# One-hot chunks for the next half spread over layer 1 and both group products

## The chip, the cores and the metric

The kernel runs on one core of a Trainium2 chip. The metric is the device time of one execution in microseconds (us), as the median of several runs. Times of single steps come from one profiled execution of the kernel before.

## What is computed

A recommendation tower for 2048 samples: 26 embedding rows of 128 values for each sample, the products of all pairs of them and of each with the dense features, and three dense layers. Cut to what matters:

```python
e  = jnp.stack([tbl_f[ids[:, f]] for f in range(26)], axis=1)   # 2048 x 26 x 128
sd = jnp.einsum('bfd,bd->bf', e, dense)
ss = jnp.einsum('bfd,bgd->bfg', e, e)
z  = jnp.concatenate([dense, sd, ss[:, iu, ju]], axis=1)        # pairs above the diagonal
h  = jnp.maximum(jnp.concatenate([z, dense], axis=1) @ W1 + b1, 0)   # 512
h  = jnp.maximum(h @ W2 + b2, 0)                                # 256
y  = h @ W3                                                     # 2048 x 1
```

## The kernel before

The batch is cut into 8 halves of 256 samples (the program's word; it counts them 0 to 7), and each half into two tiles, t = 0 and t = 1. Eighteen of the 26 tables are gathered from memory by GpSimd with one indirect DMA per table and tile (line 301), 36 in a half. The other eight tables have 1000 rows each and are kept on the chip: a row is looked up by a matrix product of the table with a one-hot matrix (`look_up`, line 325). The one-hot matrix of one such table (a unit, eight units in a half) is built by VectorE in 8 chunks of 125 x 256, one comparison each (`one_hot`, line 746, the instruction is line 750). There is room for three units (`UNITS`), so units 0 to 2 of the next half, 24 chunks, are made ahead in the current half (`one_hot_ahead`, line 778); units 3 to 7 are made in the half itself as room comes free (`one_hot_again`, line 755).

TensorE sets the order of a half (`half`, line 480). After the first half it is:

1. eight lookups (`hot`, line 314), with the transposes of the previous half's pair products between them (`back`, line 386, and `pair`, line 400);
2. layer 1 of the previous half (`layer1`, line 444), four blocks of 12 matmuls, with the transposes of the gathered rows of tile 0 (`turn`, line 339) between the first three;
3. `gram(k, 0)` (line 352), the first group product: eight banks of 4 matmuls, each matmul giving the products of four samples;
4. the transposes of tile 1 with layer 2 of the previous half between them;
5. `gram(k, 1)`, the second group product, and then layer 3 of the previous half.

The results of a group product go to two banks of PSUM in turn (`dots_ps`). Each bank is emptied by VectorE (two copies, line 774) and by ScalarE (two copies, line 596); TensorE may start bank b only when both have emptied bank b - 2 (lines 362 and 363). The dots of a half are transposed at the start of the next one.

VectorE's own list is written out by hand (its `half`, line 801). The waits that matter here: `stage_next` (line 741) waits until all transposes of a tile are done and then copies the row numbers for the next gathers into place, which GpSimd waits for; `h1_lo_out` (line 788) waits for ScalarE's high part of layer 1's output; line 818 waits for the ids that the chunks compare, line 819 for all eight lookups of the half, since the chunks overwrite the units. Then comes `dots_out` (line 766), which per bank waits for TensorE, makes the two copies and then, where its last argument has an entry for the bank, the chunks named there (first chunk, count). SyncE loads the ids for units 0 to 2 of the half after next when the last chunk of unit 2 is made (line 273).

In the first half there is no previous half: layers and the transposes back are missing, TensorE waits for the gathers, and VectorE and ScalarE still split the weights into high and low parts.

Of the kernel before, what the change touches and what calls it, by code (L numbers as in the profile page):

```python
# [55 lines left out]
GB = JT // 4  # L56
# [31 lines left out]
def build(nc, ids_tiles, ids_hot, dense_t, tables, w1_dense, w1_pairs, b1, w2, b2, w3, y):  # L88
# [4 lines left out]
    with ctx:  # L93
# [85 lines left out]
        def dots_part(t, b, s):  # L179

            at = t * JT + 4 * b
            return dots[32 * s:min(32 * s + 32, PACKED), :, at:at + 4]

        def dots_bank(b, s):
            v = dots_ps[b % 2][32 * s:min(32 * s + 32, PACKED), :].rearrange("p (g c) -> p c g", g=4)
            return v[:, s * 32:s * 32 + COLS, :]
# [6 lines left out]
        TJ, NJ, FOLD = NH, len(jobs), len(jobs) - 1  # L193

        def landed(slot, through):

            return sum(32 if j < TJ else 16 for j in range(through + 1) if jobs[j][0] == slot)

        def staged(eng, j):

            slot, parts, size = jobs[j][:3]
            eng.wait_ge(s_raw[slot], landed(slot, j))
            if j == FOLD:
                eng.wait_ge(s_fold, 1)
            return raw[slot][0:parts, 0:size]
# [350 lines left out]
        def turn_copy(eng, copy, k, t, g):  # L556

            u = t * GR + g
            eng.wait_ge(turn_full, 2 * GR * k + u + 1)
            w = len(TGROUPS[g])  # L560
            v = turn_ps[u % 2][:, 0:w * 128].rearrange("d (f s j) -> d j s f", f=w, s=SPG)
            copy(rows(t, 1 + TGROUPS[g][0], w), v).then_inc(turned_v if TURNS[u] == "v" else turned_a, 1)
# [160 lines left out]
        def _(dve):  # L723
            def copy(out, in_):
                return nc.vector.tensor_copy(out, in_)  # L725

            def rest(out, full, high):

                return nc.vector.tensor_tensor(out, full, high, ALU.subtract)  # L729

            def split(j):
                data = staged(dve, j)
                dve.wait_ge(split_hi, j + 1)
                rest(jobs[j][4], data, jobs[j][3]).then_inc(split_lo, 1)

            def stage(t, tile):

                copy(index[:, t, :], ids_sb[:, bass.ds(tile, 1), :].rearrange("p a f -> p (a f)"))\
                    .then_inc(index_ready[t], 1)

            def stage_next(k, t):

                dve.wait_ge(turn_full, 2 * GR * k + GR * (t + 1))
                stage(t, 2 * k + t + 2)

            def one_hot(n, chunks=range(HOT_CH)):

                ids = ids_cast[0:HOT_K, n * HALF:(n + 1) * HALF]
                for c in chunks:
                    out = nc.vector.tensor_scalar(onehot[0:HOT_K, n % UNITS, c, :], ids, row_id[0:HOT_K, c:c + 1], None,  # L750
                                                  ALU.is_equal)
                if c == HOT_CH - 1:
                    out.then_inc(onehot_ready, 1)

            def one_hot_again(k, n):
                dve.wait_ge(hot_done, NH * k + n - UNITS + 1)
                one_hot(n)

            def dense_rows(k):
                dve.wait_ge(s_dense, 16 * (k + 1))  # L760
                for t in range(2):
                    v = dense[:, :].rearrange("d (s t j) -> d t j s", s=SPG, t=2)
                    out = copy(rows(t, 0, 1).rearrange("d j s r -> d j (s r)"), v[:, t])
                out.then_inc(dense_in, 1)

            def dots_out(k, t, between={}, ahead={}):

                for b in range(GB):
                    if b in between:
                        between[b]()  # L770
                    dve.wait_ge(dots_full, 2 * GB * k + t * GB + b + 1)
                    for s in (0, 1):
                        out = copy(dots_part(t, b, s), dots_bank(b, s))
                    out.then_inc(dots_v, 1)
                    if b in ahead:
                        one_hot_ahead(*ahead[b])

            def one_hot_ahead(first, count):

                for i in range(first, first + count):  # L780
                    one_hot(i // HOT_CH, [i % HOT_CH])

            def pair_lo(q, i):
                dve.wait_ge(pairs_hi_ready, 2 * q + i + 1)
                ps, high, low = pair_bank(i)
                rest(low, ps, high).then_inc(misc_v, 1)

            def h1_lo_out(q, i):
                dve.wait_ge(h1_hi_ready, 2 * q + i // 2 + 1)
                part = slice(i * HALF, (i + 1) * HALF)  # L790
                rest(h1_lo[:, part], h1[:, part], h1_hi[:, part]).then_inc(h1_ready, 1)

            def dense_lo_out(k):
                dve.wait_ge(dense_split_hi, k + 1)
                rest(dense_lo[:, :], dense[:, :], dense_hi[:, :]).then_inc(dense_split, 1)

            def result(q):
                misc_wait(dve, q, LAYER3)
                copy(ys[:, bass.ds(2 * q, 2)], misc_ps[LAYER3 % 2][:, 0:2]).then_inc(misc_v, 1)

            def half(k, first):
                q = None if first else k - 1
                dense_rows(k)
                for n in range(UNITS, NH):
                    one_hot_again(k, n)
                    if first:
                        split(n)
                if not first:
                    pair_lo(q, 0)
                    pair_lo(q, 1)  # L810
                if first:
                    split(TJ)
                    dve.wait_ge(s_ids, 16)
                stage_next(k, 0)
                if not first:
                    for i in range(2):
                        h1_lo_out(q, i)
                dve.wait_ge(s_cast[0], 16 * (k + 2))
                dve.wait_ge(hot_done, NH * (k + 1))
                if first:  # L820
                    split(TJ + 1)
                dots_out(k, 0, {3: lambda: split(TJ + 2)} if first else {2: lambda: h1_lo_out(q, 2), 3: lambda: h1_lo_out(q, 3)},
                         {b: (b - 4, 1) for b in range(4, GB)})
                if first:

                    dve.wait_ge(s_raw[jobs[FOLD][0]], landed(jobs[FOLD][0], FOLD))
                    v = raw[jobs[FOLD][0]]
                    nc.vector.tensor_tensor(v[:, 0:H1], v[:, 0:H1], v[:, H1:2 * H1], ALU.add).then_inc(s_fold, 1)
                for g in range(GR):
                    if TURNS[GR + g] == "v":  # L830
                        turn_copy(dve, copy, k, 1, g)
                        if g == 1:
                            one_hot_ahead(4, 4)
                            dense_lo_out(k)
                stage_next(k, 1)
                if first:
                    split(FOLD)
                    dve.wait_ge(split_lo, NJ)

                    nc.vector.memset(pairs[:, :, MERGED + CPAIRS:POS], 0.0)  # L840
                dots_out(k, 1, {}, {b: (8 + 2 * b, 2) for b in range(GB)})
                if not first:
                    result(q)

# [10 lines left out]
            for n in range(UNITS):  # L855
# [3 lines left out]
                split(n)  # L859
            dve.wait_ge(s_cast[1], 16)  # L860
            half(0, True)
            for k in range(1, NHALF):
                dve.wait_ge(s_cast[1], 16 * (k + 1))
                half(k, False)
# [81 lines left out]
```

## Time and profile before

| what | us |
|---|---|
| median of 3 runs | 420.53 |
| lowest and highest | 419.52, 424.26 |
| the profiled execution, its own time | 420.72 |
| its span, from first to last instruction | 418.4 |
| TensorE matmuls busy | 384.3 (92%) |
| VectorE busy | 295.1 (71%) |
| GpSimd busy | 276.3 (66%) |
| ScalarE busy | 194.7 (47%) |

Busy time is the time in which an engine has an instruction in work. Matmuls overlap each other, so a busy TensorE can still lose time: the start of one instruction to the start of the next tells its pace. The profiled execution is 2.3 us longer than its span, and 0.19 us above the median.

### The profile page before, as it was taken

What the parts mean: (1) busy time and instruction counts of PE and PEld (TensorE: products, weight loads), DVE (VectorE), ACT (ScalarE), POOL (GpSimd) and SP (SyncE); (2) the same over time, 40 slices, a digit from 0 to 9 for tenths busy, and PEclk for the clock granted to TensorE, in tenths of its full rate; (3) what the DMA queues carried; (4) which work ended last, traced back from release to release, by engine and by line L of the source; (5) the groups of instructions that cost most, each with busy time, mean ns of one, the idle gap of its engine ahead of it and who ended that gap; (6) DMA issues with size and microseconds to landing.
All of it is one profiled execution on the core that took longest, in us unless ns stands there. A gap on an engine that the chain in (4) does not pass through costs nothing.

```text
span 418.4 us, 8578 instructions
## 1 busy us (share of the span) xinstructions
PE 384.3 (92%) x3176; PEld 371.8 (89%) x3176; DVE 295.1 (71%) x935; ACT 194.7 (47%) x613; POOL 276.3 (66%) x295
## 2 busy tenths in 40 slices
PE   0658689999999999999999999999999999999987
PEld 0648679999899998999899998999899998999977
DVE  5996669908794479917796379926897279935763
ACT  3436434356433753456533653356432654346532
POOL 6777777777777777767777577757777577760000
PEclk9999969999999999999999999999999999999999
DMA  7984423232233123232223122331233121330010
GB/s 213 261 250 140 168 66 90 62 109 52 65 94 114 51 71 89 53 112 57 67 90 117 42 63 66 82 108 45 71 89 112 46 64 53 94 115 1 14 40 1
DMA packets 16720, 36.57 MB, mean 87 GB/s; under 512 B 6103, under 2 KB 8023, under 8 KB 16680
## 3 DMA queue, kind: packets, MB, share of 16 engines
q0 software_dynamic: 9216, 18.89, 17.1%
q1 hardware_dynamic: 7464, 17.15, 13.2%
q8 instruction: 25, 0.41, 0.4%
q14 instruction: 15, 0.12, 0.1%
HBM read 36.01 MB, written 0.01 MB: 86 GB/s over the span
## 4 chain that ended last, share of the span: by engine, by line
PE 73%; DVE 13%; POOL 8%; issue 4%; DMA 1%; ACT 0%; POOLq 0%
PE hot_ps L328 26%; PE dots_ps L367 16%; PE misc_ps L423 14%; POOL emb L301 8%; PE turn_ps L348 7%; DVE onehot L750 7%; DVE dots L725 6%; PE misc_ps L395 3%; PE misc_ps L476 1%; PE misc_ps L409 1%; PE misc_ps L417 1%; PE misc_ps L415 1%; DMA emb<-tbl,index 1%; PE hot_ps L423 1%; PE turn_ps L423 1%
## 5 line engine op out<-in xcount | busy, mean ns | idle before, releaser
L301 POOL DMA_INDIRECT emb<-tbl,index x288 | 275.5, 957 | 98.0 <-issue 84.5
L750 DVE TENSOR_SCALAR onehot<-ids_cast,row_id 125x256 fp32r<-125x256 int32 x536 | 171.6, 381 | 7.3 <-DMA ids_cast<-ids_hot 3.0
L328 PE MATMUL hot_ps<-onehot,hot_hi 125*128 125x256 f32 x512 | 130.5, 293 | 14.7 <-DVE hot_lo L729 14.7
L367 PE MATMUL dots_ps<-embT 128*122 128x104 f32 x1024 | 127.5, 277 | 8.3 <-DVE dots L725 3.2
L367 PEld LDWEIGHTS dots_ps<-embT 128*122 128x122 f32 x1024 | 118.0, 189 | 17.3 <-DVE dots L725 12.3
L328 PE MATMUL hot_ps<-onehot,hot_lo 125*128 125x256 f32 x512 | 126.1, 285 | 0.0
L328 PEld LDWEIGHTS hot_ps<-onehot,hot_hi 125*128 125x128 f32 x512 | 99.2, 194 | 15.4 <-issue 11.7
L328 PEld LDWEIGHTS hot_ps<-onehot,hot_lo 125*128 125x128 f32 x512 | 99.4, 194 | 0.0
L596 ACT ACTIVATE dots<-dots_ps 32x104 f32<-32x104 f32 (+1 forms) x256 | 63.8, 249 | 55.1 <-PE dots_ps L367 52.2
L725 DVE COPY dots<-dots_ps 32x104 f32<-32x104 f32 x256 | 65.5, 256 | 33.7 <-PE dots_ps L367 29.5
L596 ACT ACTIVATE embT<-turn_ps 128x512 f32<-128x512 f32 (+1 forms) x64 | 39.8, 656 | 26.9 <-PE turn_ps L348 26.7
L596 ACT ACTIVATE embT<-hot_ps 128x256 f32<-128x256 f32 x64 | 28.1, 520 | 50.2 <-PE hot_ps L328 50.2
L348 PE MATMUL turn_ps<-ident,emb 128*128 128x128 f32 x288 | 41.9, 284 | 7.0 <-DMA emb<-tbl,index 6.3
L348 PEld LDWEIGHTS turn_ps<-ident,emb 128*128 128x128 f32 x288 | 33.8, 146 | 9.3 <-DMA emb<-tbl,index 6.7
L725 DVE COPY index<-ids_sb 128x26 int32<-128x26 int32 x16 | 2.9, 181 | 53.2 <-PE turn_ps L348 52.7
L596 ACT ACTIVATE pairs_all<-misc_ps 64x16 f32<-64x16 f32 (+14 forms) x124 | 14.5, 215 | 29.9 <-PE misc_ps L395 29.9
L423 PE MATMUL misc_ps<-pairs_hi,w1p_hi 128*128 128x256 f32 (+1 forms) x84 | 23.7, 282 | 0.0
L423 PE MATMUL misc_ps<-pairs_lo,w1p_hi 128*128 128x256 f32 (+1 forms) x84 | 23.7, 282 | 0.0
L423 PE MATMUL misc_ps<-pairs_hi,w1p_lo 128*128 128x256 f32 (+1 forms) x84 | 23.5, 280 | 0.0
L729 DVE TENSOR_TENSOR h_lo<-h,h_hi 128x256 fp32r<-128x256 f32 x32 | 13.0, 425 | 9.5 <-ACT h_hi L596 9.0
L632 ACT ACTIVATE h<-misc_ps,b1s 128x256 f32<-128x256 f32 x28 | 11.8, 472 | 13.7 <-PE misc_ps L423 13.7
L423 PE MATMUL misc_ps<-h_hi,w_hi 128*128 128x256 f32 x56 | 17.5, 313 | 0.0
(105 smaller groups left out, 342.2 us busy)
## 6 DMA issues: line engine op xcount, KB each, us to landing
ids_cast<-ids_hot SPq DMA_DIRECT2D x9, 640.0 KB
emb<-tbl,index POOLq DMA_INDIRECT x288
ids_cast<-ids_hot SPq DMA_DIRECT2D x9, 384.0 KB, 3.7
dots<-tbl SPq DMA_DIRECT2D x3, 448.0 KB
pairs_all<-tbl SPq DMA_DIRECT2D x3, 448.0 KB
dense<-dense_t SPq DMA_DIRECT2D x9, 128.0 KB, 2.0
h<-tbl SPq DMA_DIRECT2D x2, 448.0 KB
h<-w SPq DMA_DIRECT2D x1, 512.0 KB
```

Source lines behind the costliest of these rows:

```text
L301: pool.indirect_dma_start(emb[:, t, n * D:(n + 1) * D], None, tables[table], bass.IndirectOffsetOnAxis(index[:, t, table:table + 1], 0)).t ...
L328: mm = nc.tensor.matmul(out, part[:, c * D:(c + 1) * D], onehot[0:HOT_K, unit, c, :], start=(c == 0 and part is high), stop=(c == HOT_CH - ...
L348: mm = nc.tensor.transpose(turn_ps[u % 2][:, m * 128:(m + 1) * 128], emb[:, t, n * D:(n + 1) * D], ident[:, :])
L367: mm = nc.tensor.matmul(out[:, :, 0:COLS], group.rearrange("d s r -> d (s r)")[:, 1:PACKED + 1], group[:, :, 0:COLS], start=True, stop=True)
L395: mm = nc.tensor.transpose(ps[:, m * 128:m * 128 + PACKED], dots[0:PACKED, 2 * cp:2 * cp + 2, :].rearrange("p c g -> p (c g)"), ident[0:PA ...
L409: mm = nc.tensor.transpose(ps[:, s * 128:(s + 1) * 128], pairs[:, s, 0:128], ident[:, :])
L423: mm = nc.tensor.matmul(out, w, x, start=start and n == 0, stop=stop and n == len(terms) - 1)
L596: return nc.scalar.activation(out, in_, ACT.Copy)
L632: out = nc.scalar.activation(h1[:, m * HALF:(m + 1) * HALF], misc_ps[(LAYER1 + i) % 2][:, m % 2 * HALF:(m % 2 + 1) * HALF], ACT.Relu, bias ...
L725: return nc.vector.tensor_copy(out, in_)
L729: return nc.vector.tensor_tensor(out, full, high, ALU.subtract)
L750: out = nc.vector.tensor_scalar(onehot[0:HOT_K, n % UNITS, c, :], ids, row_id[0:HOT_K, c:c + 1], None, ALU.is_equal)
```

## The change

The 24 chunks made ahead are given other places in VectorE's list; their number, their operands and all other work stay.

| place, halves 1 to 7 | before | after |
|---|---|---|
| ahead of `stage_next(k, 0)`, in layer 1 | none | 0 to 7 |
| after `h1_lo_out` 0 and 1, ahead of gram 0 | none | 8 to 11 |
| gram 0, banks 4 to 7, one after each bank | 0 to 3 | 12 to 15 |
| between the copies of tile 1's transposes | 4 to 7 | 16 to 19 |
| gram 1 | two after each of 8 banks | one after banks 1, 3, 5, 7 |

In half 0: gram 0 keeps its four, twelve instead of four stand between the copies of tile 1's transposes, and one instead of two after each bank of gram 1. The waits of lines 818 and 819 now stand ahead of the first eight chunks, and so ahead of `stage_next(k, 0)` and `h1_lo_out`.

```diff
                 if first:
                     split(TJ)
                     dve.wait_ge(s_ids, 16)
-                stage_next(k, 0)
-                if not first:
-                    for i in range(2):
-                        h1_lo_out(q, i)
+                    stage_next(k, 0)
                 dve.wait_ge(s_cast[0], 16 * (k + 2))
                 dve.wait_ge(hot_done, NH * (k + 1))
                 if first:
                     split(TJ + 1)
-                dots_out(k, 0, {3: lambda: split(TJ + 2)} if first else {2: lambda: h1_lo_out(q, 2), 3: lambda: h1_lo_out(q, 3)},
-                         {b: (b - 4, 1) for b in range(4, GB)})
+                    dots_out(k, 0, {3: lambda: split(TJ + 2)}, {b: (b - 4, 1) for b in range(4, GB)})
+                else:
+                    one_hot_ahead(0, 8)
+                    stage_next(k, 0)
+                    for i in range(2):
+                        h1_lo_out(q, i)
+                    one_hot_ahead(8, 4)
+                    dots_out(k, 0, {2: lambda: h1_lo_out(q, 2), 3: lambda: h1_lo_out(q, 3)},
+                             {b: (8 + b, 1) for b in range(4, GB)})
...
                         if g == 1:
-                            one_hot_ahead(4, 4)
+                            one_hot_ahead(*((4, 12) if first else (16, 4)))
                             dense_lo_out(k)
...
-                dots_out(k, 1, {}, {b: (8 + 2 * b, 2) for b in range(GB)})
+                dots_out(k, 1, {}, {b: (16 + b, 1) for b in range(GB)} if first else {b: (20 + b // 2, 1) for b in range(1, GB, 2)})
```

## Rows read from the trace of the kernel before

**Rows 1.** The page: busy time, share of the span and instructions of each engine.
```profile
PE 384.3 (92%) x3176; PEld 371.8 (89%) x3176; DVE 295.1 (71%) x935; ACT 194.7 (47%) x613; POOL 276.3 (66%) x295
```

**Rows 2.** TensorE's waits: total us, times, longest us.
```profile
PE dots_ps L367 <- DVE dots L725: 3.2, 15, 0.9
```

**Rows 3.** Group product instructions in the windows of gram 1: half 0, 1, 7; all eight.
```profile
57.00:67.20 10.20, 9.53 (x64) 8.88 (x64) 0.83 0.23 62
105.45:114.20 8.75, 8.11 (x64) 7.25 (x64) 1.00 0.21 54
...
392.25:400.76 8.51, 8.11 (x64) 7.24 (x64) 1.00 0.01 2
sum 70.95, PE 66.33 PEld 59.60; mean PE 8.29 PEld 7.45
```

**Rows 4.** The same view for gram 0 of half 3.
```profile
188.61:196.01 7.40, 7.30 (x64) 7.08 (x64) 1.00 0.21 54
```

**Rows 5.** VectorE's timeline in gram 1 of half 3: start, us, then the work.
```profile
202.14 0.52 DVE L725 COPY dots<-dots_ps 32x104 f32<-32x104 f32 x2 [1.74 <-PE dots_ps L367]
202.70 0.62 DVE L750 TENSOR_SCALAR onehot<-ids_cast,row_id 125x256 fp32r<-125x256 int32 x2
203.33 0.53 DVE L725 COPY dots<-dots_ps 32x104 f32<-32x104 f32 x2
...
212.06 0.16 DVE L725 COPY ys<-misc_ps 128x2 f32<-128x2 f32 x1
```

**Rows 6.** The chain that ended last, a bank of half 3 and half 4's last lookups.
```profile
201.27 0.85 PE dots_ps L367 x8
...
223.14 5.76 PE hot_ps L328 x48
```

**Rows 7.** VectorE's timeline in half 4: own one-hots, then the layer 1 stretch.
```profile
212.83 12.34 DVE L750 TENSOR_SCALAR onehot<-ids_cast,row_id 125x256 fp32r<-125x256 int32 x40 [0.20 <-PE hot_ps L328]
...
233.76 0.18 DVE L725 COPY index<-ids_sb 128x26 int32<-128x26 int32 x1 [7.66 <-PE turn_ps L348]
235.21 0.76 DVE L729 TENSOR_TENSOR h_lo<-h,h_hi 128x256 fp32r<-128x256 f32 x2 [1.27 <-ACT h_hi L596]
237.55 0.53 DVE L725 COPY dots<-dots_ps 32x104 f32<-32x104 f32 x2 [1.58 <-PE dots_ps L367]
...
242.76 0.51 DVE L750 TENSOR_SCALAR onehot<-ids_cast,row_id 125x256 fp32r<-125x256 int32 x1
```

**Rows 8.** GpSimd's timeline, the first gather of half 5.
```profile
234.71 0.94 POOL L301 DMA_INDIRECT emb<-tbl,index  x1 [2.93 <-DVE index L725]
```

**Rows 9.** TensorE's timeline at the end.
```profile
403.24 1.02 PE L395 MATMUL misc_ps<-ident,dots 122*128 122x122 f32 x8 [1.51 <-DVE ys L725]
```

**Rows 10.** VectorE's timeline in half 0, between the transposes of tile 1.
```profile
54.18 1.27 DVE L750 TENSOR_SCALAR onehot<-ids_cast,row_id 125x256 fp32r<-125x256 int32 x4
...
55.91 0.71 DVE L725 COPY embT<-turn_ps 128x512 f32<-128x512 f32 x1
```

**Rows 11.** TensorE's timeline in half 0.
```profile
30.37 1.97 PE L348 MATMUL turn_ps<-ident,emb 128*128 128x128 f32 x8 [3.58 <-DMA emb<-tbl,index]
...
52.44 1.09 PE L348 MATMUL turn_ps<-ident,emb 128*128 128x128 f32 x8 [2.71 <-DMA emb<-tbl,index]
...
57.05 5.37 PE L367 MATMUL dots_ps<-embT 128*122 128x104 f32 x32 [0.52 <-DVE embT L725]
```

**Rows 12.** Windows in half 0: busy us of PE, PEld, DVE, ACT, POOL; then the granted clock.
```profile
33.00:34.00 1.00, 1.00 (x9) 1.00 (x9) 1.00 (x5) 0.12 (x1) 0.70 (x1) 0.87 0.23 61
...
55.00:60.00 5.00, 4.48 (x21) 3.74 (x20) 3.31 (x11) 2.13 (x5) 3.78 (x5) 0.50 0.27 78
...
60.00:61.00 1.00, 1.00 (x9) 1.00 (x8) 0.51 (x3) 0.30 (x2) 0.69 (x2) 0.72 0.04 12
```

**Rows 13.** ScalarE's timeline: the first two banks of gram 1 in half 0.
```profile
59.04 0.51 ACT L596 ACTIVATE dots<-dots_ps 32x104 f32<-32x104 f32 x2 [1.57 <-PE dots_ps L367]
60.69 0.51 ACT L596 ACTIVATE dots<-dots_ps 32x104 f32<-32x104 f32 x2 [1.14 <-PE dots_ps L367]
```

## The prediction

> **What bounds the kernel now.** I read the table of engines first: TensorE is busy for 384 of 418 us, the next engine for 295 [rows 1]. So the question is where TensorE loses time inside its own list. Its waits name VectorE's copies of the dots only 15 times with 3.2 us in all [rows 2]. That looks small, but matmuls overlap and a slowed stream hides its gaps, so I compared the same work in two places by its window. Both group products of a half have 64 instruction records. Gram 0 takes 7.40 us [rows 4], gram 1 takes 8.5 to 8.75 us in each of halves 1 to 7, and 10.20 us in half 0, where the mean clock is 0.83 [rows 3]. At its own pace a bank takes TensorE 0.85 us [rows 6], eight banks 6.8 us. VectorE's timeline says why gram 1 is slower: two copies (0.53 us) and two chunks (0.62 us), so the copies of one bank start 1.19 us after those of the bank before [rows 5]. With two PSUM banks TensorE cannot run ahead of that for long. In gram 1 VectorE sets the pace; everywhere else in halves 1 to 7 I take TensorE as the limit.
>
> **Gram 1 of halves 1 to 7.** Before, the seven windows hold 70.95 - 10.20 = 60.75 us [rows 3]. After, banks 1, 3, 5, 7 carry one chunk and the others none. By the pieces of rows 5, VectorE needs 0.53 + 0.04 = 0.57 us for a bank without a chunk and 0.57 + 0.31 = 0.88 us for one with a chunk, 0.73 us on average, below TensorE's 0.85 us; the 0.03 us by which the longer one overruns is made up in the next bank. What is late next is TensorE itself. The two ends for a gram 1 are 6.8 us, TensorE's own pace, and 7.40 us, gram 0's, whose last four banks carry a chunk each. I take 6.95 us, near the first, since here only every other bank carries one: 7 x 6.95 = 48.65 us, **a gain of 12.1 us** (bounds 8.95 and 13.15).
>
> **The eight chunks in layer 1.** In half 4 the lookups end at 223.14 + 5.76 = 228.90 us [rows 6], and VectorE waits 7.66 us for the transposes of tile 0 before it copies the row numbers at 233.76 us [rows 7]. The moved wait for the lookups is thus over at 228.9 us. The wait for the ids costs nothing: that load is issued at the end of gram 1 of the half before, about 212 us [rows 5], 17 us earlier. Forty chunks in a row took 12.34 us, 0.31 us each, and the longest single one shown is 0.51 us [rows 7]. So eight end at 228.9 + 2.5 = 231.4 us, at worst at 233.0 us, still ahead of 233.76 us. Behind the moved waits stand the copy of the row numbers, for which GpSimd waits, and the low parts of layer 1's output, for which TensorE's layer 2 waits; neither becomes late. I count nothing. If the cover went, GpSimd would be next: its first gather of half 5 comes after 2.93 us of idle time [rows 8]. A half becomes about 1.75 us shorter, so this idle time shrinks to 1.2 us and the gathers still do not set the pace.
>
> **The four chunks ahead of gram 0.** The low parts end at 235.21 + 0.76 = 235.97 us and the first copy of gram 0 starts at 237.55 us, after 1.58 us of waiting [rows 7]. Four chunks take 1.24 us, at worst 2.04 us. I count nothing; the bad end is 0.5 us in each of seven halves, 3.5 us. In gram 0 and between the copies of tile 1's transposes the number of chunks is as before: nothing. SyncE's next load of ids follows the last chunk of unit 2, which stays behind bank 7.
>
> **The end.** TensorE idles 1.51 us at 403.24 us for VectorE's copy of ys [rows 9], which comes late because VectorE leaves gram 1 some 2 us behind TensorE. After the change VectorE is behind by one copy pair and one chunk, about 0.9 us, and layer 3 covers most of that. I take **0.8 us gained** (bounds 0 and 1.2).
>
> **Half 0.** Here the change costs. Eight more chunks stand ahead of the copy of tile 1's transposes at 55.91 us [rows 10], for which gram 1 waits [rows 11]. At 0.31 us that is 2.5 us; the copy would end at 56.62 + 2.5 = 59.1 us and gram 1 start at 59.15 instead of 57.05 us, 2.1 us later. TensorE's idle time there grows from 0.52 to about 2.6 us, near the 2.71 us after which [rows 11] the granted clock was 0.50 from 55 to 60 us, the 1.2 GHz level [rows 12]. At that level two banks start 60.69 - 59.04 = 1.65 us apart [rows 13]. When does the clock rise? At 0.72 in the slice from 60 to 61 us it rose at 60.6 us, 8.2 us after TensorE had begun again at 52.44 us with short breaks; earlier, it began at 30.37 us without breaks and rose at 33.3 us (0.87 in that slice), 2.9 us later [rows 11, 12]. I take 5 us from 59.15: three banks at 1.65 and five at 0.925 us (7.40 / 8, one chunk per bank as in gram 0's second part) end at 59.15 + 4.95 + 4.6 = 68.7 us, against 67.20 us before: **a loss of 1.5 us**. If the clock rises at 60.6 us as before, the loss is 0; at 8.2 us after the start it is 3.0 us.
>
> The Trainium skill, "TensorE: Matmul & The Clock Gate", section "HAM oscillation — how this bites in real kernels", says that waits between groups of matmuls throttle the array again and each group then starts cold. The trace agrees at 52.44 us. By that rule, read at its harshest, the whole gram 1 of half 0 would run cold; that is the second rival below.
>
> **Sum.** 12.1 + 0.8 - 1.5 = 11.4 us gained. Against the profiled execution, 420.72 us (span 418.4 and 2.3 us around it), that is **409.3 us**. The profiled execution lies 0.2 us above the median of the runs, 420.53 us; I leave that aside.
>
> **Rivals.**
> 1. Gram 1 takes gram 0's 7.40 us, because handing a bank over costs more than the sums show. For it: gram 0 does not reach 6.8 us either. Against: gram 0 also carries two low parts between its banks. Gain 8.95 + 0.5 - 1.5 = 7.95: 412.8 us.
> 2. In half 0 the clock stays at the low level for all of gram 1. It ends at 59.15 + 8 x 1.65 = 72.35 us, 5.15 us late: 420.72 - 12.9 + 5.15 = 413.0 us. For it: the idle time grows fivefold. Against: without breaks it took 2.9 us to rise.
> 3. Chunks in the layer 1 stretch last 0.51 us each and the four ahead of gram 0 delay it by 0.5 us in seven halves: 409.3 + 3.5 = 412.8 us. For it: single chunks did take that long. Against: forty in a row took 0.31 us each beside the same gathers.
> 4. The change does not do what it says: gram 1's pace is TensorE's own there and stays 8.7 us; only half 0's loss is left: about 422 us. For it: the waits named are only 3.2 us. Against: gram 0 runs the same 64 records in 7.40 us.
> 5. Slower: the gap in half 0 leaves the clock low beyond gram 1, into half 1. At half the rate each us of work costs one more. The gram alone takes 5.15 of the 12.9 us; 7.75 us of the following lookups at the low level (15.5 us, until 88 us) eat the rest, and that is the point from which it decides. If all lookups of half 1 (18 us) ran so, the time would be 420.72 - 12.9 + 5.15 + 18 = 431 us. For it: a gap of this size did lower the clock. Against: in the trace it rose again at 60.6 us and is 1.00 in the windows of the later halves [rows 3, 12].
>
> **How the numbers follow.** The forecast has 0.58, rival 1 0.20, rival 2 0.08, rival 3 0.05, rival 4 0.05, rival 5 0.04. A run of this kernel tells about 1% (4.2 us) from no change, so faster is below 416.3 us: the forecast and rivals 1 to 3, 0.91; same is rival 4, 0.05; slower is rival 5, 0.04. The forecast's own range joins its bounds: with gram 1 at 6.8 us, the end at 1.2 us and no loss in half 0 it is 406.4 us, with gram 1 at 7.1 us and a loss of 3.0 us it is 411.9 us. Rivals 1 to 3 lie near 413 us; the range ends at 414.5 us to take them in, and begins at 406.
>
> **What would show it.** Right: windows of gram 1 near 7 us in halves 1 to 7, gram 0 still 7.40 us, eight chunks in one row behind the lookups and the copy of row numbers still waiting for the transposes behind them, four chunks ending by the first copy of gram 0, GpSimd's idle time per half down to about 1.2 us, TensorE's idle time at the end near 0.7 us, and in half 0 a gap of 2.6 us ahead of gram 1. Wrong: gram 1 above 7.4 us, gram 0 longer than before, GpSimd without idle time and TensorE waiting for gathers, or the granted clock low beyond 70 us.

## The result

The changed kernel takes 409.27 us (median of 4 runs, 408.15 to 410.24) against 420.02 us for the kernel before in the same job. The ratio is 0.972, with a 95% interval of 0.965 to 0.980. The profiled execution took 408.98 us with a span of 406.9 us, 11.5 us less than before. The forecast was 409.3 us, its range 406 to 414.5 us. The eleven runs of the kernel before in the first job of experiments go from 418.5 us at a mean granted clock of 0.996 to 423.6 us at 0.980, so a difference of 2 us between two single profiles can come from the runs alone.

### The profile page after: what moved, and what is told of

It is laid out like the page before. It is cut to its first block, busy times and chain, and to the rows that moved or that the text cites. A ratio compares the mean times of both kernels' runs of the same rounds, so it can differ in the third digit from the quotient of the medians.

```text
span 406.9 us, 8578 instructions
## 1 busy us (share of the span) xinstructions
PE 375.2 (92%) x3176; PEld 369.7 (91%) x3176; DVE 294.3 (72%) x935; ACT 194.6 (48%) x613; POOL 275.3 (68%) x295
## 3 DMA queue, kind: packets, MB, share of 16 engines
q1 hardware_dynamic: 7464, 17.15, 13.7%
## 4 chain that ended last, share of the span: by engine, by line
PE 88%; POOL 4%; DVE 3%; issue 3%; DMA 2%; ACT 0%; POOLq 0%; DVEq 0%
PE hot_ps L328 28%; PE dots_ps L367 28%; PE misc_ps L423 15%; PE turn_ps L348 8%; POOL emb L301 4%; PE misc_ps L395 3%; PE misc_ps L476 1%; DMA emb<-tbl,index 1%; DVE onehot L750 1%; PE misc_ps L409 1%; PE misc_ps L417 1%; PE misc_ps L415 1%; PE hot_ps L423 1%; PE turn_ps L423 1%; PE dots_ps L423 1%
## 5 line engine op out<-in xcount | busy, mean ns | idle before, releaser
L328 PE MATMUL hot_ps<-onehot,hot_lo 125*128 125x256 f32 x512 | 127.5, 287 | 0.0
L367 PE MATMUL dots_ps<-embT 128*122 128x104 f32 x1024 | 119.2, 274 | 8.5 <-DVE embT L725 3.7
L367 PEld LDWEIGHTS dots_ps<-embT 128*122 128x122 f32 x1024 | 116.1, 189 | 10.9 <-issue 5.1
L328 PEld LDWEIGHTS hot_ps<-onehot,hot_lo 125*128 125x128 f32 x512 | 100.5, 196 | 0.0
L348 PE MATMUL turn_ps<-ident,emb 128*128 128x128 f32 x288 | 39.9, 274 | 3.5 <-DMA emb<-tbl,index 2.2
L348 PEld LDWEIGHTS turn_ps<-ident,emb 128*128 128x128 f32 x288 | 32.4, 141 | 5.6 <-ACT embT L596 2.4
L632 ACT ACTIVATE h<-misc_ps,b1s 128x256 f32<-128x256 f32 x28 | 11.8, 472 | 13.7 <-PE misc_ps L423 13.7
L423 PEld LDWEIGHTS misc_ps<-pairs_hi,w1p_lo 128*128 128x128 f32 (+1 forms) x84 | 16.0, 190 | 0.0
```

Source lines behind the costliest of these rows:

```text
L328: mm = nc.tensor.matmul(out, part[:, c * D:(c + 1) * D], onehot[0:HOT_K, unit, c, :], start=(c == 0 and part is high), stop=(c == HOT_CH - ...
L348: mm = nc.tensor.transpose(turn_ps[u % 2][:, m * 128:(m + 1) * 128], emb[:, t, n * D:(n + 1) * D], ident[:, :])
L367: mm = nc.tensor.matmul(out[:, :, 0:COLS], group.rearrange("d s r -> d (s r)")[:, 1:PACKED + 1], group[:, :, 0:COLS], start=True, stop=True)
L423: mm = nc.tensor.matmul(out, w, x, start=start and n == 0, stop=stop and n == len(terms) - 1)
L632: out = nc.scalar.activation(h1[:, m * HALF:(m + 1) * HALF], misc_ps[(LAYER1 + i) % 2][:, m % 2 * HALF:(m % 2 + 1) * HALF], ACT.Relu, bias ...
```

## The profile after

The page's table of engines answers to [rows 1]. TensorE loses 9 us of busy time although it runs the same instructions, 8.1 us of it in the windows of gram 1 (66.33 us in [rows 3], 58.19 us below): the same 64 records counted as 8.11 us of work before and as 7.00 to 7.16 us in halves 1 to 7 now, so time lost inside the stream had been counted as busy.

```profile
PE 375.2 (92%) x3176; PEld 369.7 (91%) x3176; DVE 294.3 (72%) x935; ACT 194.6 (48%) x613; POOL 275.3 (68%) x295
```

The group product instructions in the windows of gram 1, for halves 0, 1, 4 and 7 and all eight (window, length, busy time of TensorE's matmuls and weight loads, granted clock, DMA), answer to [rows 3]:

```profile
59.17:67.91 8.74, 8.73 (x64) 8.73 (x64) 0.80 0.26 68
106.17:113.33 7.16, 7.16 (x64) 7.00 (x64) 1.00 0.19 52
...
244.94:251.94 7.00, 7.00 (x64) 6.98 (x64) 1.00 0.22 57
...
383.19:390.19 7.00, 7.00 (x64) 6.98 (x64) 1.00 0.02 4
sum 58.20, PE 58.19 PEld 57.64; mean PE 7.27 PEld 7.21
```

Halves 1 to 7 hold 58.20 - 8.74 = 49.46 us instead of 60.75 us: 11.3 us gained. Halves 1 to 3 need 7.16 us, halves 4 to 7 need 7.00 us; when the same kernel ran again, all seven needed 7.00 us (below). Gram 0 is unchanged (half 3, as [rows 4]):

```profile
186.18:193.58 7.40, 7.28 (x64) 7.08 (x64) 1.00 0.20 50
```

VectorE's timeline in the layer 1 stretch of half 4 answers to [rows 7]:

```profile
225.04 2.41 DVE L750 TENSOR_SCALAR onehot<-ids_cast,row_id 125x256 fp32r<-125x256 int32 x8 [2.91 <-PE hot_ps L328]
229.79 0.18 DVE L725 COPY index<-ids_sb 128x26 int32<-128x26 int32 x1 [2.34 <-PE turn_ps L348]
...
231.91 1.38 DVE L750 TENSOR_SCALAR onehot<-ids_cast,row_id 125x256 fp32r<-125x256 int32 x4
233.48 0.53 DVE L725 COPY dots<-dots_ps 32x104 f32<-32x104 f32 x2 [0.18 <-PE dots_ps L367]
```

The former wait of 7.66 us is now a wait for the lookups, eight chunks, and still 2.34 us of waiting for the transposes, so the row numbers are not late. The former 1.58 us ahead of gram 0 holds four chunks and 0.18 us of rest.

At the end TensorE waits 0.58 us for the copy of ys, not 1.51 [rows 9]. GpSimd still waits for row numbers, 1.36 us instead of the 2.93 of [rows 8], from half 6's gathers on:

```profile
391.74 1.03 PE L395 MATMUL misc_ps<-ident,dots 122*128 122x122 f32 x8 [0.58 <-DVE ys L725]
```

```profile
276.83 0.94 POOL L301 DMA_INDIRECT emb<-tbl,index  x1 [1.36 <-DVE index L725]
```

Half 0 answers to [rows 10 to 12]. VectorE's timeline, TensorE's, and the windows (the granted clock is the third number from the end):

```profile
54.50 3.67 DVE L750 TENSOR_SCALAR onehot<-ids_cast,row_id 125x256 fp32r<-125x256 int32 x12
...
58.43 0.69 DVE L725 COPY embT<-turn_ps 128x512 f32<-128x512 f32 x1
```

```profile
51.88 1.04 PE L348 MATMUL turn_ps<-ident,emb 128*128 128x128 f32 x8
...
59.17 8.95 PE L367 MATMUL dots_ps<-embT 128*122 128x104 f32 x64 [3.65 <-DVE embT L725]
```

```profile
58.00:59.00 1.00, 0.00 (x0) 0.00 (x0) 1.00 (x3) 0.00 (x0) 0.79 (x1) 1.00 0.25 66
59.00:60.00 1.00, 0.82 (x5) 0.83 (x5) 0.91 (x4) 0.00 (x0) 0.91 (x1) 0.67 0.38 64
60.00:61.00 1.00, 1.00 (x6) 1.00 (x6) 0.00 (x0) 0.00 (x0) 0.69 (x2) 0.50 0.63 199
...
62.00:63.00 1.00, 1.00 (x8) 1.00 (x8) 0.27 (x2) 0.27 (x2) 0.69 (x2) 0.62 0.23 57
```

TensorE stands still for 3.65 us while VectorE makes twelve chunks; then the clock falls to 0.50, the 1.2 GHz level, and is back at 62.8 us. Lookups of half 1 begin at 67.91 us, 0.71 us later than before. 11.3 + 0.9 - 0.7 = 11.5 us is the whole difference of the spans.

## The experiments

Three questions were open: what half 0 costs, what floor gram 1 has now, and why gram 0 stays at 7.40 us. The first four kernels ran in one job (kernel before: 420.42 us), the last four in another on another chip (421.20 us).

| kernel | median us | ratio to before | 95% interval |
|---|---|---|---|
| half 0 as before | 407.01 | 0.968 | 0.964 to 0.973 |
| no chunk in gram 1 | 408.91 | 0.973 | 0.969 to 0.976 |
| eight in gram 1, none in gram 0 | 411.25 | 0.978 | 0.973 to 0.982 |
| four more ahead of gram 0 | 412.88 | 0.982 | 0.978 to 0.987 |
| changed kernel again | 410.60 | 0.975 | 0.971 to 0.979 |
| high part in two | 408.11 | 0.969 | 0.965 to 0.973 |
| half 0 spread | 406.74 | 0.966 | 0.962 to 0.970 |
| all three | 406.56 | 0.964 | 0.960 to 0.969 |

**Half 0 as before.**

```diff
-    one_hot_ahead(*((4, 12) if first else (16, 4)))
+    one_hot_ahead(*((4, 4) if first else (16, 4)))
-    dots_out(k, 1, {}, {b: (16 + b, 1) for b in range(GB)} if first else ...)
+    dots_out(k, 1, {}, {b: (8 + 2 * b, 2) for b in range(GB)} if first else ...)
```

> The changed kernel, with half 0's places put back as they were before the change: four chunks between the copies of tile 1's transposes and two after each bank of gram 1. Theory (the change costs in half 0, because eight more chunks stand ahead of a copy that gram 1 waits for): the idle time of TensorE ahead of gram 1 in half 0 falls from 3.65 to about 0.5 us, gram 1 of half 0 takes about 10 us again instead of 8.74 us, and the time is 0.7 to 1.5 us below the changed kernel's 409.3 us, so about 408.2 us. Rival (half 0 gains as much in gram 1 as it loses ahead of it): 409.3 us, or up to 1 us more.

It is 2.3 us below the changed kernel's first median, more than expected. TensorE's timeline and the window of gram 1 in half 0 say why:

```profile
52.12 1.09 PE L348 MATMUL turn_ps<-ident,emb 128*128 128x128 f32 x8 [0.68 <-DMA emb<-tbl,index]
...
56.21 5.19 PE L367 MATMUL dots_ps<-embT 128*122 128x104 f32 x40 [0.71 <-DVE embT L725]
```

```profile
56.21:64.93 8.72, 8.13 (x64) 7.28 (x64) 1.00 0.26 69
```

The gap is 0.71 us, as expected, but gram 1 takes 8.72 us, not 10: in this run TensorE waited only 0.68 us for tile 1's gathers (2.71 us in the kernel before [rows 11]) and the clock stayed at 1.00. Sixteen chunks at full clock cost gram 1 8.7 us here as in the later halves before.

**No chunk in gram 1.**

```diff
-    one_hot_ahead(0, 8)
+    one_hot_ahead(0, 12)
-    one_hot_ahead(8, 4)
+    one_hot_ahead(12, 4)
...
-    ... if first else {b: (20 + b // 2, 1) for b in range(1, GB, 2)})
+    ... if first else {})
```

> The changed kernel, with no chunk in gram 1 of halves 1 to 7: its four go to the row ahead of the copy of row numbers in layer 1 (12 there). Theory (TensorE's own pace of 0.85 us a bank is the floor of gram 1, and the layer 1 stretch has 2.3 us of room left): gram 1 takes 6.85 to 7.0 us in all seven halves instead of 7.15 or 7.00, the copy of row numbers still waits for the transposes (1.1 us instead of 2.3), and the time is 408 to 409.3 us. Rival (the handover of a bank between the engines, not the chunks, holds gram 1 above TensorE's pace, or the longer row delays the gathers): no windows below 7.0 us, or TensorE waiting for gathers, 409.3 us or more.

Gram 1 takes 7.00 us in every half, shown for half 1 in its window:

```profile
106.05:113.05 7.00, 7.00 (x64) 6.98 (x64) 1.00 0.40 109
```

So 7.00 us is the least that gram 1 showed, and four chunks cost it nothing in halves 4 to 7 of the first profile, 0.16 us in halves 1 to 3, and nothing in any half when the changed kernel ran again. The copy of row numbers in half 4 still waits 0.86 us behind its twelve chunks. The time, 408.91 us, lies within the noise of the changed kernel's.

**Eight in gram 1, none in gram 0.**

```diff
-    {b: (8 + b, 1) for b in range(4, GB)})
+    {})
-    one_hot_ahead(*((4, 12) if first else (16, 4)))
+    one_hot_ahead(*((4, 12) if first else (12, 4)))
-    ... if first else {b: (20 + b // 2, 1) for b in range(1, GB, 2)})
+    ... if first else {b: (16 + b, 1) for b in range(GB)})
```

> The changed kernel, with one chunk after each of the eight banks of gram 1 in halves 1 to 7 and none in gram 0. Theory (VectorE's time per bank decides: 0.88 to 0.93 us with a chunk against TensorE's 0.85): gram 1 grows from about 7.07 to 7.3 to 7.4 us and gram 0 shrinks from 7.40 to 7.0 to 7.2 us, the two cancel and the time is within 1 us of 409.3 us. Rival (gram 0's 7.40 us comes from the low parts and the handover, not from its chunks): gram 0 stays at 7.40 us, gram 1 goes to 7.4 us and the time is about 411.5 us.

The theory fell for gram 0. The windows of gram 0 in half 1 and of gram 1 in half 4:

```profile
94.60:102.00 7.40, 7.28 (x64) 7.08 (x64) 1.00 0.20 53
...
246.19:253.38 7.19, 7.19 (x64) 7.17 (x64) 1.00 0.22 57
```

Without any chunk gram 0 still takes 7.40 us, and eight chunks cost gram 1 only 0.17 to 0.3 us. With the other kernels this makes a row: none, four, eight and sixteen chunks in gram 1 go with 7.00, 7.00 to 7.16, 7.17 to 7.30 and 8.5 to 8.75 us. The time, 411.25 us, is near the rival's, but for another reason. From the first lookup of half 1 to the end this profile takes 340.2 us, the two of the changed kernel 339.0 and 338.5 us. So 1.2 to 1.7 us are gram 1 and the end; the other 0.9 us between this profile and the first of the changed kernel lie in half 0 (first lookup of half 1 at 68.82 and 67.91 us), where the code is the same. ScalarE's timeline at the start of gram 0 in half 4 gives another candidate:

```profile
235.32 0.63 ACT L596 ACTIVATE h_hi<-h 128x512 fp32r<-128x512 f32 x1
235.97 1.08 ACT L596 ACTIVATE dots<-dots_ps 32x104 f32<-32x104 f32 x4
```

ScalarE makes a high part of layer 1's output for 0.63 us before it empties bank 1.

**Four more ahead of gram 0.**

```diff
-    one_hot_ahead(8, 4)
+    one_hot_ahead(8, 8)
...
-    ... if first else {b: (20 + b // 2, 1) for b in range(1, GB, 2)})
+    ... if first else {})
```

> As the kernel without chunks in gram 1, but its four moved chunks stand in the row ahead of gram 0 (eight there instead of four), where VectorE has 0.18 us of room left, and not in the layer 1 row. Theory (the room ahead of gram 0 is what hides the four chunks of the change): VectorE's first copy of gram 0 comes 4 x 0.31 - 0.18 = 1.06 us later in each of seven halves, gram 0 takes 8.2 to 8.5 us and the time is 6 to 7.5 us above that of the kernel without chunks in gram 1, about 415 us. Rival (two banks of PSUM take up most of a late start): gram 0 grows by 0.5 us or less and the time is at most 412 us.

The windows of gram 0 in halves 1, 4 and 7, and VectorE's row ahead of gram 0 in halves 4 and 7:

```profile
94.83:102.74 7.91, 7.28 (x64) 7.05 (x64) 1.00 0.19 50
234.62:242.65 8.03, 7.28 (x64) 7.06 (x64) 1.00 0.22 56
374.78:382.35 7.57, 7.28 (x64) 7.05 (x64) 1.00 0.01 3
```

```profile
234.10 2.63 DVE L750 TENSOR_SCALAR onehot<-ids_cast,row_id 125x256 fp32r<-125x256 int32 x8
...
374.25 2.19 DVE L750 TENSOR_SCALAR onehot<-ids_cast,row_id 125x256 fp32r<-125x256 int32 x8
```

Gram 0 grew by 0.5 to 0.6 us in six halves and by 0.17 us in the last, and the time is 4.0 us above the kernel without chunks in gram 1. The room ahead of gram 0 is indeed used up by the change's four chunks, but a first copy that is 1 us late (2.03 us after the start of gram 0 in half 4, 1.04 us in the kernel without chunks in gram 1) costs only half of that. Against gram 1's 7.00 us the whole microsecond is there (8.03 us); 0.40 us of it were lost before, to another cause, which a later experiment looks for. Both numbers lie between the two theories.

**The changed kernel again**, unaltered.

> The changed kernel unaltered, beside the three below. Theory: 409 to 410 us, 0.970 to 0.976 of the kernel before. In half 0 it shows TensorE idle for 2.5 to 3.7 us ahead of gram 1, and the granted clock at 0.50 for part of gram 1, as in its first profile; if the profile shows no low clock there, the loss in half 0 is the delay alone, about 2.5 us.

410.60 us, 0.975: the first ratio again. TensorE's timeline in half 0, and the windows of gram 1 in halves 0 and 1:

```profile
59.78 9.56 PE L367 MATMUL dots_ps<-embT 128*122 128x104 f32 x64 [3.84 <-DVE embT L725]
```

```profile
59.78:69.12 9.34, 9.31 (x64) 9.14 (x64) 0.77 0.27 70
107.37:114.37 7.00, 7.00 (x64) 6.98 (x64) 1.00 0.22 56
```

TensorE stood still for 3.84 us ahead of gram 1, which took 9.34 us at a mean clock of 0.77. In halves 1 to 7 gram 1 took 7.00 us each time, so the 0.16 us of the first profile do not belong to the program.

**High part in two.**

```diff
-    {1: lambda: first or layer1_hi(q, 1), 3: ...
+    {1: lambda: first or layer1_hi(q, 1, 2), 2: lambda: first or layer1_hi(q, 1, 3), 3: ...
-    dve.wait_ge(h1_hi_ready, 2 * q + i // 2 + 1)
+    dve.wait_ge(h1_hi_ready, 3 * q + max(i, 1))
```

(`layer1_hi` takes the block of 256 columns as a third argument.)

> The changed kernel; ScalarE's second high part of layer 1's output (0.63 us, ahead of its copies of bank 1 of gram 0) is made in two pieces of about 0.4 us, ahead of banks 1 and 2. Theory (this piece of ScalarE's work, not VectorE's chunks, keeps gram 0 at 7.40 us, since gram 0 stayed at 7.40 us without any chunk): gram 0 takes 7.1 to 7.25 us in halves 1 to 7 and the time is 1 to 2 us below the changed kernel run beside it. Rival (VectorE's two low parts between the banks set gram 0's pace): gram 0 stays at 7.35 to 7.40 us and the time does not change.

The window of gram 0 in half 3, and ScalarE's timeline in it:

```profile
186.45:193.65 7.20, 7.20 (x64) 7.10 (x64) 1.00 0.19 49
```

```profile
188.04 0.42 ACT L596 ACTIVATE h_hi<-h 128x256 fp32r<-128x256 f32 x1
188.48 0.51 ACT L596 ACTIVATE dots<-dots_ps 32x104 f32<-32x104 f32 x2
189.02 0.42 ACT L596 ACTIVATE h_hi<-h 128x256 fp32r<-128x256 f32 x1
```

Gram 0 falls to 7.20 us. Half of what gram 0 had above gram 1's 7.00 us was ScalarE's long piece; what the other half is stays open. The median is 2.5 us lower. Of that the profiles show 1.2 us behind half 0 (337.3 against 338.5 us from the first lookup of half 1 on), which is gram 0, and 0.3 us in half 0, where the code is the same; the rest is not assigned.

**Half 0 spread.**

```diff
-    one_hot_ahead(*((4, 12) if first else (16, 4)))
+    one_hot_ahead(*((4, 4) if first else (16, 4)))
...
     stage_next(k, 1)
     if first:
+        one_hot_ahead(8, 3)
...
-    dots_out(k, 1, {}, {b: (16 + b, 1) for b in range(GB)} if first else ...)
+    dots_out(k, 1, {}, {b: (11 + b, 1) for b in range(GB)} if first else ...)
+    if first:
+        one_hot_ahead(19, 5)
```

> The changed kernel with other places in half 0 alone: four chunks between the copies of tile 1's transposes (not twelve), three after the copy of row numbers, one after each bank of gram 1, and five behind gram 1, while TensorE is in the first lookup of half 1. Theory (half 0 loses by the delay of gram 1 and by the low clock behind the gap, not by the number of chunks): the gap ahead of gram 1 is 0.5 to 1 us, gram 1 of half 0 takes 7.2 to 7.7 us where the clock is 1.00, TensorE does not wait for a unit in half 1, and the time is 2 to 4 us below the changed kernel run beside it. Rival (the five late chunks delay the units of half 1, or the start of the run decides): 409 us, with TensorE waiting for one-hots in half 1.

```profile
57.83 1.95 PE L367 MATMUL dots_ps<-embT 128*122 128x104 f32 x16 [1.11 <-DVE embT L725]
```

```profile
57.83:65.57 7.74, 7.51 (x64) 7.29 (x64) 1.00 0.31 76
```

TensorE's timeline and the window of gram 1 in half 0: a gap of 1.11 us, 7.74 us at full clock, and no wait for one-hots in half 1. The time is 3.9 us below the changed kernel beside it. This profile has a low clock too, but earlier: in gram 0 of half 0, ahead of which TensorE had stood still for 2.51 us. The window from gram 0 to the first transpose of tile 1:

```profile
42.53:53.09 10.56, 10.19 (x64) 10.01 (x64) 0.70 0.50 162
```

In the first profile of the changed kernel this stretch took 8.24 us (43.64 to 51.88 us). TensorE then did not wait for the gathers of tile 1 here.

**All three.** The edits of the two kernels above and of the one without chunks in gram 1.

> The two kernels above together, and no chunk in gram 1 of halves 1 to 7 (its four in the layer 1 row). Theory (the three gains lie in different stretches and add): 1 to 2 us from gram 0, 2 to 4 us from half 0 and 0.4 us from gram 1: 404 to 406 us, with GpSimd's gathers close to the pace of a half (45 us of 45.9). Rival (shorter halves make TensorE wait for the gathers): gains do not add, 406 us or more, and TensorE waits for gathers in the later halves.

406.56 us: it does not beat the kernel with half 0 spread by more than the intervals allow. TensorE never waited for gathers after half 0, so the rival's reason is not it. TensorE's timeline in half 0 and windows of gram 1 in half 0, gram 0 and gram 1 in half 3:

```profile
53.45 1.09 PE L348 MATMUL turn_ps<-ident,emb 128*128 128x128 f32 x8 [2.78 <-DMA emb<-tbl,index]
...
57.80 9.57 PE L367 MATMUL dots_ps<-embT 128*122 128x104 f32 x64 [0.53 <-DVE embT L725]
```

```profile
57.80:67.14 9.34, 9.34 (x64) 9.15 (x64) 0.77 0.26 69
184.73:191.94 7.21, 7.21 (x64) 7.10 (x64) 1.00 0.18 47
197.04:204.04 7.00, 7.00 (x64) 6.99 (x64) 1.00 0.41 120
```

The later halves gained as planned (7.21 and 7.00 us): from the first lookup of half 1 on the profile takes 337.1 us, that of the kernel with half 0 spread 339.2 us. Half 0 lost most of it again in this profile: behind 2.78 us of waiting for gathers the low clock fell on gram 1, which took 9.34 instead of 7.74 us, and half 1 began at 67.14 instead of 65.57 us.

From the first transpose of tile 1 to the first lookup of half 1, the profiles took 14.8 us (before), 16.0 and 16.7 (changed), 12.8 (half 0 as before), 12.5 (half 0 spread) and 13.7 (all three). The kernel before and all three had the low clock there after a wait for gathers of 2.7 to 2.8 us; the changed kernel had it, without such a wait in its two profiles, from its own gap of 3.7 to 3.8 us; the two shortest had neither, and in the profile with half 0 spread a low clock lay just ahead of this stretch, in gram 0.

All ten profiles together say what that costs. Six have the change's half 0: a gap of 2.5 to 3.8 us, the low clock in gram 1 each time, and half 1 begins at 67.8 to 69.1 us. Four have another: a gap of 0.5 to 1.1 us, the low clock in gram 1 in two of them, and half 1 begins at 64.9 to 67.2 us, in the mean 2.4 us earlier. In two of the six (no chunk in gram 1, four more ahead of gram 0) TensorE had waited only 0.72 and 1.26 us for the gathers, and the clock fell inside the gap, at 56.9 and 57.5 us.

The Trainium skill, "TensorE: Matmul & The Clock Gate", section "HAM oscillation — how this bites in real kernels", says that waits between groups of matmuls throttle the array again. These half 0 rows agree, with 9.34 us at a clock of 0.77 against 7.74 us at 1.00. A group behind a wait need not start at the low clock, though: behind the waits of 2.71 and 2.78 us the first eight transposes took 1.09 us, as in the run whose clock stayed at 1.00 (at the low clock 1.97 us, [rows 11]), and the clock fell 1.3 and 1.8 us after TensorE had begun again.

## Why the prediction was right, and where it was not

- **Gram 1 of halves 1 to 7** carried the forecast: 12.1 us forecast, 11.3 measured. The mechanism was right, the size a little off: eight banks at TensorE's own pace take 7.00 us, not 8 x 0.85 = 6.8 us and not the 6.95 I took. In the first profile halves 1 to 3 lose 0.16 us more beside one long chunk, in the second they do not.
- **The eight chunks in layer 1** cost nothing, as said: 2.34 us of waiting are left, 2.4 were worked out. GpSimd keeps 1.36 us of idle time (1.2 forecast), though only from half 6's gathers on; earlier its gathers run without a break and still come in time.
- **The four ahead of gram 0** fit with 0.18 us to spare. The experiment with four more shows that the room is real, and that the price beyond it, 0.5 to 0.6 us for a copy 1 us late, is about half.
- **The end** gave 0.93 us, forecast 0.8.
- **Half 0** lost 0.71 us in the profile, forecast 1.5; that the two lie so near each other is luck more than the steps. Gram 1 began at 59.17 us as forecast (59.15). I had both kernels run it from a low clock that the gathers had left, and took the clock to stay low 5 us more. In the changed kernel's profiles the gathers came in time and the clock was full up to the gap, so the transposes ended at 55.52 us, a microsecond earlier than in the kernel before; the gap became 3.65 us instead of 2.6, and the clock fell with it, for 3.4 us in the first profile. Against a half 0 without either wait, the change costs there 3.2 us (16.0 against 12.8 us), in the mean of all profiles 2.4 us, and by the ratios 1.7 or 2.7 us (0.9683 against 0.9724 or 0.9747, of 420 us).
- **A step that failed** is the reading of gram 0: I put its 7.40 us down to its chunks and low parts on VectorE and used 0.925 us as the pace of a bank with a chunk. Without chunks it stayed at 7.40 us; ScalarE's 0.63 us ahead of bank 1 makes half of the excess. A bank with a chunk costs 0.90 us (7.19 / 8). In the sum only half 0's last banks rested on this reading; the upper bound of gram 1 and the first rival did as well.
- Of the rivals, the first (gram 1 at 7.40 us) and the fourth (no gain) are refuted by the windows; the second and fifth by the clock, back at 62.8 us; the third by the rows of eight and four chunks, which took 2.41 and 1.38 us in half 4.

## What to carry to other kernels

Where two engines hand banks to each other, compare the same work in two places by its window: the list of waits showed 3 us, the windows 11. Work made ahead belongs where its engine waits for the bound engine, not between the copies that the bound engine waits for, and each place has its own room (here 4.8 us in layer 1, 2.41 + 2.34, and 1.6 us ahead of gram 0). A first iteration has other waits than the rest, so a placement that is free later can open a gap there, and behind the gap the clock.

## What was not expected

Chunks often take longer beside the gathers, though not always. Of the rows above, eight in a row took 2.63 us in half 4 and 2.19 us in the last half, where no gather runs, 0.33 and 0.27 us each; but in half 2 of the kernel without chunks in gram 1 four took 1.11 us, 0.28 us each, beside gathers. A single one in gram 1 took 0.35 us in most halves, with gathers or without. In halves 1 to 3 of the first profile of the changed kernel the first one took 0.57 us and the copies behind it ran together (half 3, VectorE's timeline):

```profile
201.12 0.57 DVE L750 TENSOR_SCALAR onehot<-ids_cast,row_id 125x256 fp32r<-125x256 int32 x1
201.71 1.17 DVE L725 COPY dots<-dots_ps 32x104 f32<-32x104 f32 x4
```

The Trainium skill, "SBUF — State Buffer", section "Who interferes with whom", says that a VectorE instruction with at most one SBUF input, outside the two-port modes, does not contend with GpSimd. Whether a chunk, which reads one tensor and one scalar per partition, runs outside those modes, no run here shows. The same chunk took 0.35 us when the kernel ran again beside the same gathers, so whether GpSimd's own work, the gathers' transfers or something else makes it longer stays open.
